# Two attention layers and two expert layers: exponentials of VectorE, joins of the expert halves, the score bound's spare path and the bias, each done in another way

### What is the reference?

```python
x = x + attn_a(layernorm(x))     # 16 heads of 8, causal; q = k = v = the normed x
x = x + ffn(layernorm(x))        # 8 experts, each token goes to its best 2
x = x + attn_b(layernorm(x))     # 16 heads of 8, every query sees every key
x = x + ffn(layernorm(x))

def attn_b(x):
    q, k, v = heads(x @ w_qkv)
    attn = softmax(einsum('bhnd,bhmd->bhnm', q * 8 ** -0.5, k))
    return merge(einsum('bhnm,bhmd->bhnd', attn, v)) @ w_proj + b_proj

def ffn(x):
    ids, w = top_2_of_softmax(x @ router_w.T)
    return sum(w[:, e] * ((silu(x @ w_gate[e]) * (x @ w_up[e])) @ w_down[e]) for e in experts)
```

### What does the change do?

In the masked attention VectorE computes no exponentials any more, and the second pair's value products are no longer put off by up to three steps; in the full attention three of the chosen steps of some segments move. The expert halves of the first expert layer are joined to x by three identity matmuls into PSUM and a copy on ScalarE. VectorE takes the blocks between the layers in another order, and the projections use other PSUM banks. The spare path is written as loops over tiles. The projection's bias is spread over the partitions once at the start, and GpSimd adds it to x during the full attention. At the start ScalarE's queue, and no longer SyncE's, writes the query rows of block 0 and loads the first queries. Some rows of the query and key tiles are zeroed for the looped path, and semaphores are shared between the two attentions.

```diff
-QK_BANKS = (2, 4, 6, 2)
+QK_BANKS = (2, 4, 2, 4)
-LATE = 3
+LATE = (0, 3)
...
-        if not SHARE or st < 2 or st > len(STEPS[n]) - 8:
+        if n == 0 or st < 2 or st > len(STEPS[n]) - 8:
             continue
-        if n:
-            take = t in ((2, 11, 14) if i == 0 and b > 0 else (2, 5, 8, 11, 14))
-        else:
-            take = b > 0 and t < TPB * b and t in ((), (3,) if i == 0 else (1, 3) if i == 3 else (3,),
-                                                  (4, 7) if i == 0 else (1, 4, 7),
-                                                  (4, 7, 10) if i == 0 else (1, 4, 7, 10))[b]
-        if take:
+        if t in ((2, 5, 13) if i == 0 and b > 0 else (2, 5, 8, 11, 14)):
             chosen.append(st)
...
-            def join_sums():
-                for g in range(NBLK):
-                    ts = slice(TPB * g, TPB * (g + 1))
-                    pool.wait_ge(choices_in[g], 32)
-                    pool.tensor_tensor(chosen[0][:, ts, :], chosen[0][:, ts, :], chosen[1][:, ts, :], ALU.add).then_inc(s_half, 1)
-                    pool.wait_ge(s_half, g + 1)
-                    pool.tensor_tensor(x[:, ts, :], x[:, ts, :], chosen[0][:, ts, :], ALU.add).then_inc(s_sum, 1)
+            def add_bias():
+                for b in range(NBLK):
+                    ts = slice(TPB * b, TPB * (b + 1))
+                    pool.wait_ge(s_z[2], b + 1)
+                    pool.wait_ge(attn[1]["ex"], 20 + 24 * b)
+                    pool.tensor_tensor(x[:, ts, :], x[:, ts, :],
+                                       bias[:, :].rearrange("p (o d) -> p o d", o=1).broadcast_to([P, TPB, D]),
+                                       ALU.add).then_inc(s_biased, 1)
...
+            def copy_joined(g):
+                act.wait_ge(s_join, g + 1)
+                act.copy(x[:, TPB * g:TPB * (g + 1), :], ps[:, 6 + g % 2, :].rearrange("p (t d) -> p t d", d=D)).then_inc(s_xc, 1)
...
+            for k, ready in enumerate((s_head, s_mid, s_low)):
+                act.wait_ge(ready[0], 1)
+                act.dma_start(*rows_of_part(0, 0, 0, k)).then_inc(rows_w[0][0], 16)
+            act.wait_ge(rows_w[0][0], 3 * 16)
+            for j in range(2):
+                act.dma_start(*query_rows(0, 0, 0, j)).then_inc(q_in[0], 16)
...
-                    for r in range(HG * TILES):
+                    with dve.Fori(0, HG * TILES) as r:
                         dve.wait_ge(g_sc, i * HG * TILES + r + 1)
-                        dve.tensor_reduce(row_max[:, r:r + 1], ps[:, 0:NBLK, :].rearrange("p b n -> p (b n)"),
+                        dve.tensor_reduce(row_max[:, bass.ds(r, 1)], ps[:, 0:NBLK, :].rearrange("p b n -> p (b n)"),
                                           AX_X, ALU.max).then_inc(g_mx, 1)
...
-            for g in range(NBLK):
-                dve.wait_ge(s_sum, g + 1)
-                statistics(g)
-                if g % 2 == 1:
-                    deviations(g - 1, g + 1)
-                    normalised(2, g - 1)
-                    normalised(2, g)
-                    if g == 1:
-                        remainders(0)
-                        block_reach(0)
-                        low_parts(0)
+            for g in (0, 2):
+                for h in range(g, g + 2):
+                    dve.wait_ge(s_xc, h + 1)
+                    statistics(h)
+                deviations(g, g + 2)
+                if g:
+                    remainders(0)
+                normalised(2, g)
+                if g:
+                    low_parts(0)
+                normalised(2, g + 1)
             remainders(1)
+            block_reach(0)
+            low_parts(1)
             block_reach(1)
-            low_parts(1)
+            remainders(2)
             block_reach(2)
             score_bound()
-            remainders(2)
             remainders(3)
             low_parts(2)
             low_parts(3)
...
+                def join(g):
+
+                    pe.wait_ge(choices_in[g], 32)
+                    if g >= 2:
+                        pe.wait_ge(s_xc, g - 1)
+                    ts = slice(TPB * g, TPB * (g + 1))
+                    for k, src in enumerate((x, chosen[0], chosen[1])):
+                        ins = pe.matmul(ps[:, 6 + g % 2, :], ident[:, :], src[:, ts, :], start=k == 0, stop=k == 2)
+                    ins.then_inc(s_join, 1)
+
+                for g in range(NBLK - 1):
+                    join(g)
                 for g in range(NBLK):
...
                     transposes(2, g, 0)
+                    if g == 0:
+                        join(NBLK - 1)
...
                     for h in range(HG):
-                        for t in range(TILES):
-                            r = (i * HG + h) * TILES + t
-                            if r:
-                                pe.wait_ge(g_mx, r)
-                            rows = slice(HALF * (h % 2), HALF * (h % 2) + ROWS)
+                        pe.wait_ge(g_rows, 64 + 32 * (2 * i + h // 2 + 1))
+                        with pe.Fori(0, TILES) as t:
+                            pe.wait_ge(g_mx, 1 + (i * HG + h) * TILES + t)
                             for c in range(NBLK):
...
-                        pe.matmul(dst, attT[:, P * j:P * (j + 1)], wproj[:, :], start=True, stop=False)
-                        ins = pe.matmul(dst, ones_row[:, :], bproj[:, :], start=False, stop=True)
+                        ins = pe.matmul(dst, attT[:, P * j:P * (j + 1)], wproj[:, :], start=True, stop=True)
```

More of the change, by code:

```diff
@@ L108, in late @@
     left = len(STEPS[n]) - 1 - st
-    return 0 if n == 0 and SEGS[STEPS[n][st][0]][0] == 0 else min(LATE, (left + 1) // 2)
+    return min(LATE[n], (left + 1) // 2)
 def late_at(n, p):
-    return [st for st in range(max(0, p - LATE), min(p + 1, len(STEPS[n]))) if st + late(n, st) == p]
+    return [st for st in range(max(0, p - LATE[n]), min(p + 1, len(STEPS[n]))) if st + late(n, st) == p]
 def seg_done(n, q):
@@ L149, in hybrid_kernel @@
         bproj = sb("bproj", [1, D])
+        bias = sb("bias", [P, D])
         rw = sb("rw", [EXPERTS, D])
@@ L163, in hybrid_kernel @@
         qa = sb("qa", [P, Q_RING, 2, BLK], BF16)
+        q_flat = qa[:, :, :, :].rearrange("r a p n -> r (a p n)")
         vs = sb("vs", [P, TILES, V_COLS])
@@ L279, in hybrid_kernel @@
         ones_in = sem("ones_rows_in")
[L280 to L284, removed]
+        attn = [dict(sc=sem(f"{n}_scores"), ex=sem(f"{n}_exps"), v0=sem(f"{n}_values_first_pair"),
+                     v1=sem(f"{n}_values_second_pair")) for n in "ab"]
+        for k, v in dict(cl="score_taken", ch="exp_chain", dx="vector_exps", ev="acc_copied", tr="acc_transposed", nm="normalised",
+                         rc="reciprocal", on="quotient", lc="logits_copied", lg="logits").items():
+            attn[0][k] = attn[1][k] = sem(v)
         s_staged = sem("values_staged")
@@ L292, in hybrid_kernel @@
         s_warm = sem("table_warm")
+        s_bb, s_bbc, s_biased = sem("bias_spread"), sem("bias_copied"), sem("bias_added")
+        s_join, s_xc = sem("block_joined"), sem("x_copied")
         s_rt, s_rtc = sem("router_transposed"), sem("router_copied")
@@ L307, in hybrid_kernel, with rows_of_part, query_rows @@
         block = ctx.enter_context(nc.Block())
+        def rows_of_part(n, g, side, k):
+            cols = slice(BLK * g, BLK * (g + 1))
+            dst = rows_dram[side].rearrange("h (d t) n -> (h d) t n", t=TERMS)
+            at = [t for t in range(TERMS) if (Q_PARTS, K_PARTS)[side][t] == k]
+            step = at[1] - at[0] if len(at) > 1 else 1
+            src = part(n, g, side, k).rearrange("p (o n) -> p o n", o=1)
+            return dst[:, at[0]:at[-1] + 1:step, cols], src.broadcast_to([P, len(at), BLK])
+        def query_rows(i, b, at, j):
+            return (qa[HALF * j:HALF * j + ROWS, at, :, :], rows_by_half[0, i, j, :, :, BLK * b:BLK * (b + 1)])
         @block.sync
@@ L320, in write_rows @@
             def write_rows(n, g, side):
-                cols = slice(BLK * g, BLK * (g + 1))
-                parts = (Q_PARTS, K_PARTS)[side]
-                dst = rows_dram[side].rearrange("h (d t) n -> (h d) t n", t=TERMS)
                 unit = g + 1 if n == 0 else 2 * g + (1 - side) + 1
                 for k, ready in enumerate((s_head, s_mid, s_low)):
-                    at = [t for t in range(TERMS) if parts[t] == k]
-                    step = at[1] - at[0] if len(at) > 1 else 1
-                    src = part(n, g, side, k).rearrange("p (o n) -> p o n", o=1)
                     sp.wait_ge(ready[n], unit)
-                    sp.dma_start(dst[:, at[0]:at[-1] + 1:step, cols],
-                                 src.broadcast_to([P, len(at), BLK])).then_inc(rows_w[side][g], 16)
+                    sp.dma_start(*rows_of_part(n, g, side, k)).then_inc(rows_w[side][g], 16)
             def load_keys(n, c, rest):
@@ L363, in max_pass_loads @@
                     sp.wait_ge(rows_w[0][c], 2 * 3 * 16)
-                for i in range(GROUPS):
[L365 to L368, removed]
```

(91 more changed lines are left out.)

22 lines of the change are left out of this document (11 added, 11 removed).

### Where does the old version spend its time?

The page is one execution under the profiler, slowest core; times in us unless marked ns, Lnnn a source line. Parts: engine busy times, 40 slices in busy tenths (PEclk is TensorE's granted clock), DMA queues, the critical chain, the costliest instruction groups (busy, mean ns, idle before and its releaser), DMA issues.

```text
span 1154.5 us, 19807 instructions
## 1 busy us (share of the span) xinstructions
PE 979.4 (85%) x6805; PEld 395.9 (34%) x6805; DVE 773.6 (67%) x1843; ACT 805.6 (70%) x1015; POOL 234.3 (20%) x323
## 2 busy tenths in 40 slices
PE   3989899899829999256999999999999999549993
PEld 1222222222218888131222222222222222338882
DVE  7366687667574545456888588868885886455553
ACT  2968699799703444037999899989998999114441
POOL 2423113011105666400000000000000000016662
PEclk9989899999958999577999999999999999659997
DMA  7567000000011111359000000000000000011114
GB/s 197 136 213 179 1 1 1 1 2 1 1 42 35 48 49 47 85 163 223 8 9 9 8 9 9 8 9 1 1 1 2 1 2 1 0 52 47 47 47 130
DMA packets 57013, 52.66 MB, mean 46 GB/s; under 512 B 6667, under 2 KB 52340, under 8 KB 56916
## 3 DMA queue, kind: packets, MB, share of 16 engines
q1 hardware_dynamic: 51872, 40.85, 13.2%
q0 software_dynamic: 5056, 10.70, 3.1%
HBM read 30.15 MB, written 21.18 MB: 44 GB/s over the span
## 4 chain that ended last, share of the span: by engine, by line
PE 60%; DVE 18%; ACT 9%; issue 5%; DMA 5%; POOL 2%; SPq 0%; POOLq 0%; DVEq 0%; ACTq 0%
PE ps L1229 24%; PE ps L1199 16%; ACT ring L629 9%; PE ps L1332 9%; PE ps L1340 4%; DMA ring<-token_rows,row_in 2%; DVE temps L831 2%; DMA choice_rows<-ring,row_out 1%; PE ps L1237 1%; DVE temps L840 1%; DVE temps L847 1%; DVE ring L865 1%; DVE temps L851 1%; PE ps L1126 1%; POOL ring L551 1%
## 5 line engine op out<-in xcount | busy, mean ns | idle before, releaser
L629 ACT ACTIVATE ring<-ps 128x1024 f32<-128x1024 f32 (+3 forms) x832 | 688.1, 1041 | 70.3 <-PE ps L1199 69.7
L1229 PE MATMUL ps<-ring,vs 128*32 128x512 f32 (+3 forms) x3328 | 454.2, 590 | 0.8 <-DVE ring L865 0.8
L1199 PE MATMUL ps<-qa,ka 51*128 51x512 bf16 (+4 forms) x1664 | 282.5, 379 | 37.8 <-DVE temps L831 12.8
L1199 PEld LDWEIGHTS ps<-qa,ka 51*128 51x128 bf16 (+1 forms) x1664 | 70.9, 93 | 442.8 <-ACT ring L629 394.6
L551 POOL DMA_INDIRECT ring<-token_rows,row_in x80 | 77.4, 968 | 630.1 <-DVE row_in L988 572.7
L642 ACT ACTIVATE ring<-ps 128x256 f32<-128x256 f32 (+1 forms) x114 | 51.8, 455 | 132.6 <-PE ps L1332 132.1
L831 DVE TENSOR_SCALAR temps<-ps 128x512 f32<-128x512 f32 x102 | 70.0, 687 | 87.7 <-PE ps L1199 87.4
L1229 PEld LDWEIGHTS ps<-ring,vs 128*32 128x32 f32 x3328 | 69.5, 109 | 128.8 <-issue 111.5
L485 POOL TENSOR_SCALAR_AFFINE_SELECT ring<-ring 128x256 f32<-128x256 f32 x128 | 62.8, 501 | 225.8 <-ACT ring L629 224.4
L1332 PE MATMUL ps<-ring,wg 128*128 128x256 f32 x304 | 93.8, 391 | 1.2 <-DVE ring L1017 1.2
L1332 PE MATMUL ps<-ring,wu 128*128 128x256 f32 x304 | 92.6, 387 | 0.0
(11 more groups left out here) (168 smaller groups left out, 622.9 us busy)
## 6 DMA issues: line engine op xcount, KB each, us to landing
qa<-score_rows SPq DMA_DIRECT2D x64, 96.0 KB
ka<-score_rows SPq DMA_DIRECT2D x16, 288.0 KB, 4.9
ring<-choice_rows SPq DMA_DIRECT2D x16, 256.0 KB, 4.8
score_rows<-zT SPq DMA_DIRECT2D x8, 384.0 KB, 3.0
score_rows<-ring SPq DMA_DIRECT2D x6, 384.0 KB, 3.7
token_rows<-zx SPq DMA_DIRECT2D x8, 272.0 KB, 3.6
score_rows<-zT SPq DMA_DIRECT2D x8, 256.0 KB, 3.2
wg<-in_L_ffn_w_gate_dram SPq DMA_DIRECT2D x8, 256.0 KB, 6.4
```

The source lines that it names most:

```text
L629: act.activation(probs[pr][:, st % depth, 0:heads, 0:w], ps[:, 2 * slot:2 * slot + heads, 0:w], ACT.Exp, scale=SCALE).then_inc(s["ex"], 1)
L1199: ins = pe.matmul(ps[:, 2 * slot + jj, 0:w], ka[rows, i, pr, P * t:P * (t + 1)], qa[rows, q % Q_RING, pr, BLK - w:BLK], start=True, stop=True)
L1229: ins = pe.matmul(ps[32 * h:32 * (h + 1), 6 + q % 2, BLK - w:BLK], vs[:, t, c0:c0 + 32], probs[pr][:, st % (RING0, RING1)[pr], j, 0:w], st ...
```

### How fast was the old version?

| what | us |
|---|---|
| median of the timed runs | 1157.85 |
| the profiled execution's own time | 1156.26 |
| its span in the profile | 1154.5 |
| TensorE (PE) busy | 979.4 |
| ScalarE (ACT) busy | 805.6 |
| VectorE (DVE) busy | 773.6 |
| GpSimd (POOL) busy | 234.3 |

### Faster or slower?

The kernel now needs 3.5% less time.

The changed kernel takes 1117.11 us, the median of four runs (1114.74 to 1119.61), beside 1157.37 us (1156.4 to 1160.3): a ratio of 0.9648, 95% interval 0.9616 to 0.9681, 40.3 us less. The profiled execution took 1119.04 us, its span is 1117.3 us, 37.2 less than the span of before.

A forecast was written before the change was run, and what follows sets the result against it. It took TensorE and ScalarE as close in the masked attention, and a serial chain over four engines between the layers. Terms -10 - 5 - 2 + 2 = -15 us gave 1143 us, range 1130 to 1154.

The forecast's parts named there:

- the masked attention: Masked attention: thirty steps lose VectorE's help, some TensorE waits go away; together 2 us more.
- The terms between the layers: Serial chain between the layers: projections and flag about 10 us earlier, first score after the flag 5 us sooner, joins nothing.
- the start: Start of the kernel: query loads followed key loads by 2.4 us on one queue; two queues save about 2 us.
- the bias: The projection's bias, no longer added by matmul: counted for nothing.
- the putting off: Second pair's value products in the masked attention: no term in the sum; its removal appears only in the slower case.
- The extra work: ScalarE in the masked attention: 30 steps x 0.31 = 9 us more work, part of it in idle time.
- The waits: Masked attention: TensorE's waits for VectorE's taking of scores, 5.2 us in the stretch read, go away.
- The block order between the layers: Between the layers: VectorE makes blocks 2 and 3 statistics before waiting for ScalarE; projections and flag about 10 us earlier.
- The joins: Between the layers: identity joins cost about what GpSimd's adds cost; counted as nothing.
- The jump over the unrolled spare path: From flag to TensorE's first score: idle time read as a jump over code; loops make it 5 us less.
- The way to a slower kernel that the prediction named: Masked attention: 48 diagonal steps' value products wait 0.48 us each for GpSimd's clearing; 1173 us; slower given 0.07.

### Why was the prediction wrong?

It forecast a faster kernel, 15 us less, and 40.3 us less were measured. The largest part of the outcome, the masked attention, had been counted with the wrong sign, so that the kernel became faster at all was right mainly for a reason that had not been foreseen. The terms between the layers came about but reached the time only in part, the start brought nothing, and the bias and the putting off had been left out.

The step that failed first is the masked attention, which the prediction put at 2 us more: 9 us more work on ScalarE, less some waits that go away. It became 21.1 us shorter (288.7 to 267.6 us), and this is the main cause of the outcome. The extra work was sized well: ScalarE's busy time rose by 9.8 us. The waits were sized badly. The prediction took the 5.2 us that TensorE waited in one stretch of 80 us for VectorE to take scores as their whole price, though in the same 80 us ScalarE stood idle for 7.3 us before its full exponentials for want of scores. Over the whole masked attention ScalarE's waits for scores fell by 30.8 us, from 41.2 to 10.4.

The waits came from where VectorE's exponentials fell in its queue. VectorE took scores behind the layer norm of the block that had just ended; TensorE stood still for 4.82 and 4.60 us in two places, and in the first the granted clock was 0.50 just behind the wait, so that eight value matmuls took 1.93 us, not 1.07. With VectorE's thirty exponentials back in the masked attention alone, and with them the putting off of the second pair's value products by up to three steps, the changed kernel took 1140.66 us, against 1117.11: these two are 23.6 of the 40.3 us. With the same but for the six exponentials that fall into the first segment of a block (its first four heads) it took 1121.44. So six of thirty, in the segments where VectorE makes the layer norm, carry 19.2 us. The other twenty-four helped a little: with none of them and the putting off in place it took 1125.21 us, 3.8 more, with intervals that just overlap. The putting off itself costs 8.1 us (1125.21 against 1117.11), which the prediction's sum had at nothing. In that run ScalarE waited 16.5 us for scores in the masked attention, against 10.4, nearly all of the difference around the ends of segments; why the scores come late there stays open.

The block order between the layers was counted at 10 us, and the stretch became that much shorter: from the first join of the expert halves to the flag that decides on the spare path it was 47.6 us (474.02 to 521.58) and is 37.2 (454.26 to 491.46). The joins and the PSUM banks of the projections changed in the same stretch, and none of the three was put back alone. The joins were counted at nothing; from the first join to the first turn of block 0 it was 12.95 us before (474.02 to 486.97) and is 13.58 (454.26 to 467.84). The jump over the unrolled spare path was counted at 5 us and came out on the spot, 7.59 us from the flag to the first score before and 1.77 after. But of the 14.8 us by which the full attention starts sooner, 9.5 are given back in its first segment, where ScalarE waits 6.40 us for row writes to DRAM and the granted clock is 0.50 from 513 to 517 us, behind that wait; 5.3 us are left. The writes were the next limit, and the prediction followed the chain only to the first score, not to the first exponential that needs memory the writes still hold. With the path unrolled again the kernel took 1118.96 us, which cannot be told from 1117.11: of the 5 us of that term nothing that these runs can tell reached the time.

The bias counted for nothing in the prediction. With its matmuls put back the kernel took 1131.67 us, 14.6 more. They stand where ScalarE waits for TensorE, they make a projection last 3.46 us, not 1.09, and the clock falls to 0.50 behind them. Taking them off is what the full attention and the stretch after it gained, 10.8 us between the two traces. Moving VectorE's steps there brought nothing, since with the old steps the kernel took 1114.86 us, against 1117.11.

At the start 2 us were expected from a second queue, and the first score came at 21.31 us, against 21.28. The query loads were issued at 16.96 us in place of 17.59, but the key loads at 16.74 in place of 15.20; the query writes now ran beside the key writes, which may be why. The Trainium skill says in "DMA: Bandwidth & Descriptors", section "Issuing engines are not separate DMA queues", that starting transfers from several engines saves only the time it takes to initiate them, as they run on the same 16 DMA engines; the trace agrees, with 0.03 us of difference.

The way to a slower kernel that the prediction named, value products waiting on GpSimd's clearing once they are no longer put off, did not come up: TensorE waited 0.2 us for it in the whole masked attention.

### What carries over to other kernels?

Work lent to a second engine is priced by where in that engine's queue it falls: six of thirty lent steps, those in the segments of a layer norm, cost 19.2 us, and the other twenty-four paid a little. A wait on TensorE is to be priced with what the engines behind it lose and with the clock after it, not by its own length. And a stage that starts sooner is followed until the next thing it waits for; here 9.5 of 14.8 us were lost again where row writes held memory, a wait that the trace of before did not have.

### What did the runs show of the hardware that was not expected?

The granted clock fell while the profile's row of TensorE was full. With the bias added by matmuls again that row showed 4.00 of 4.00 us from 627 to 631, with a stretch of 3.46 us in which projections of 128 rows alternated with matmuls of one row, and the clock was 0.77 there and 0.50 in the next 4 us, which is the lower of its two levels, 1.2 GHz. In the kernel after, without the one-row matmuls, it was 1.00 throughout. Twice the matmuls took three times as long: from start to start 0.22 us each (3.46 / 16), against 0.14 (1.09 / 8). The ends of matmuls in that row are modelled, so TensorE may have stood still inside it. The Trainium skill says in "TensorE: Matmul & The Clock Gate", section "What's actually happening", that the clock gate goes by how busy the engine has been recently; the trace differs if busy is what that row counts, 4.00 of 4.00 us, and no run here shows whether TensorE was in truth less busy than its row. The row, at least, did not tell of the fall.

A jump over unrolled code that is never run took time on TensorE, though none that reached the end: 7.65 us from the flag to the first score with the path unrolled, 1.77 us with loops.
